# A reordered prologue, attention end and program end, with ten idle products on TensorE, in a transformer block with latent attention and a gated feed-forward part

### What is the reference?

```python
x = x + _L0_attn_ref(_layernorm(x), Wq, Wkv_down, Wk_up, Wv_up, Wout)   # 16 heads of 64, latent of 32, causal
x = x + _L0_ffn_ref(_layernorm(x), gate_w, gate_b, rms_w, w1, b1, w2, b2)

# attention
latent = einsum('bld,dc->blc', x, Wkv_down)
attn   = softmax(where(mask, q . (latent Wk_up) / sqrt(64), -inf))
out    = einsum('bqhd,hdo->bqo', attn . (latent Wv_up), Wout)
# feed-forward: 8 experts of 256 hidden units, all computed, summed, times one gate per token
h   = gelu(einsum('nd,edh->neh', x, w1) + b1)
y   = einsum('neh,ehd->ned', h, w2) + b2
out = (y * norm_g[:, None, None]).sum(axis=1)
```

### Which lines change?

In the prologue, the turning of Wv_up (`turn_small_weights` for v) and the product Wvo (`weights_vo`) move on TensorE from between the first sequence's latents and second sequence's queries to behind the last scores of sequence 0, into other banks; their copies on ScalarE move with them, and the wait for Wvo goes to the first step. ScalarE does one copy of a constant ahead of its first use of PSUM. VectorE takes the first maxima before the low parts of the queries of sequence 1, and normalizes sequence 2 behind the split of the maxima. TensorE does ten products on the identity matrix, whose result nobody reads, once three quarters of the first maxima are there.

At the end of attention, `normalize_chunk(0, 0)` moves on VectorE from the middle of the last but one step to the start of the last; `invert_sums(B - 1)` and `gate_max(0)` move into the first chunk, behind the low parts of hidden blocks 1 and 2; ScalarE makes hidden block 0 before its last copy of the attention output.

At the end of the program, the last chunk's bias, transposes, final product and store are done in two halves, in two banks.

```diff
@@ -216,6 +216,7 @@
         bank_y = SB_[:, 1, :]
         up_banks = [SB_[:, 2, :], SA[:, 0, :], SA[:, 1, :], SA[:, 2, :]]
         sum_banks = [banks[1], banks[0]]
+        last_banks = [bank_y, banks[1]]
         b1_in, gw_in, b2_in = sem("b1_in"), sem("gw_in"), sem("b2_in")
         small_ready, gwh_done, small_done, w_hi_done, w_lo_done = [sem(n_) for n_ in
@@ -332,11 +333,18 @@
                 def chunk_step(c, r, u, more):
+                    if not more:
+                        for n in range(2):
+                            first = c * CT + n * CT // 2
+                            sp.wait_ge(y_done, NC + n)
+                            sp.dma_start(out_tiles[:, first:first + CT // 2, :],
+                                         y[u][:, n * CT // 2:n * CT // 2 + CT // 2, :]).then_inc(stored[u], 16)
+                        return
                     sp.wait_ge(y_done, c + 1)
                     sp.dma_start(out_tiles[:, bass.ds(c * CT, CT), :], y[u][:, :, :]).then_inc(stored[u], 16)
                 chunks(sp, chunk_step)
                 for u in range(2):
-                    sp.wait_ge(stored[u], 16 * (NC // 2))
+                    sp.wait_ge(stored[u], 16 * (NC // 2 + u))
             @block.gpsimd
             def _(pool):
@@ -465,8 +473,9 @@
             @block.scalar
             def _(act):
                 act.dma_start(wlat[:, :], Wkv).then_inc(lat_in, 16)
+                act.wait_ge(zeroed, 7)
+                act.activation(gelu_of_zero[:, :], zero_col[:, :], ACT.Copy)
                 act.wait_ge(k_zeroed, 1)
-                act.wait_ge(zeroed, 7)
                 act.wait_ge(kT_ready, 1)
                 for s in range(2):
                     half = slice(HD * s, HD * s + HD)
@@ -479,7 +488,7 @@
                 def copy_v():
                     act.wait_ge(vT_ready, 1)
-                    act.activation(wvT, SB_[:, 2, H // 2 * C:H * C].rearrange("p (g c) -> p g c", c=C), ACT.Copy).then_inc(v_copied, 1)
+                    act.activation(wvT, banks[1][:, 0:H // 2 * C].rearrange("p (g c) -> p g c", c=C), ACT.Copy).then_inc(v_copied, 1)
                 def copy_A():
                     act.wait_ge(A_ready, 1)
@@ -489,7 +498,7 @@
                 def copy_vo():
                     act.wait_ge(vo_ready, 1)
                     for s in range(2):
-                        ins = act.activation(Wvo[:, s::2, :], SB_[:, s, 0:NG // 2 * D].rearrange("p (t o) -> p t o", o=D), ACT.Copy)
+                        ins = act.activation(Wvo[:, s::2, :], banks[s][:, 0:NG // 2 * D].rearrange("p (t o) -> p t o", o=D), ACT.Copy)
                     ins.then_inc(vo_copied, 1)
                 def copy_xT(b):
@@ -544,16 +553,26 @@
                 copy_xT(0)
                 copy_A()
                 high_latents(0, 0)
-                copy_v()
                 high_queries(0, None)
                 copy_xT(1)
-                copy_vo()
                 high_latents(1, 1)
                 high_queries(1, None)
+                copy_v()
+                copy_vo()
                 def high_x(c, u):
                     act.wait_ge(xT2_ready, c + 1)
                     act.activation(x_hi[u], bank_x(c), ACT.Copy).then_inc(xhi_done, 1)
+
+                def hidden(c, k):
+                    act.wait_ge(up_ready, HC * c + k + 1)
+                    if k >= NH or after(c, 1):
+                        act.wait_ge(down_done, HC * c + k + 1 - NH)
+
+                    act.activation(h_hi[k % NH][:, :], up_banks[k % RU], ACT.Gelu,
+                                   bias=b1_col[:, k:k + 1]).then_inc(hhi_done, 1)
+                    act.activation(hid[k % NH][:, :], up_banks[k % RU], ACT.Gelu,
+                                   bias=b1_col[:, k:k + 1]).then_inc(hid_done, 1)
                 stack_m(0, 0, 0)
@@ -569,8 +588,10 @@
                         exps(i, 3, u)
                         act.activation(gelu_of_zero[:, :], zero_col[:, :], ACT.Gelu)
-                        for t in range(1, NG):
-                            copy_o(i, t)
+                        copy_o(i, 1)
+                        copy_o(i, 2)
+                        hidden(0, 0)
+                        copy_o(i, 3)
                         return
                     exps(i, 0, u)
                     if ahead >= 2:
@@ -602,14 +623,8 @@
                     for k in range(HC):
                         if more and k == 10:
                             high_x(c + 1, 1 - u)
-                        act.wait_ge(up_ready, HC * c + k + 1)
-                        if k >= NH or after(c, 1):
-                            act.wait_ge(down_done, HC * c + k + 1 - NH)
-
-                        act.activation(h_hi[k % NH][:, :], up_banks[k % RU], ACT.Gelu,
-                                       bias=b1_col[:, k:k + 1]).then_inc(hhi_done, 1)
-                        act.activation(hid[k % NH][:, :], up_banks[k % RU], ACT.Gelu,
-                                       bias=b1_col[:, k:k + 1]).then_inc(hid_done, 1)
+                        if k or after(c, 1):
+                            hidden(c, k)
                 chunks(act, chunk_step)
             @block.vector
@@ -776,6 +791,20 @@
                     if after(c, 1):
                         dve.wait_ge(yT_turned, c)
                     dve.tensor_scalar(yT[:, :], sum_banks[u][:, :], b2_col[:, :], None, ALU.add).then_inc(yT_done, 1)
+
+                def last_bias(n):
+                    half = slice(n * CH // 2, n * CH // 2 + CH // 2)
+                    dve.wait_ge(down_done, HC * NC)
+                    dve.wait_ge(yT_turned, NC - 1)
+                    dve.tensor_scalar(yT[:, half], sum_banks[1][:, half], b2_col[:, :], None, ALU.add).then_inc(yT_done, 1)
+
+                def last_finish(n):
+                    dve.wait_ge(yT_turned, NC + n)
+                    for k in range(n * CT // 2, n * CT // 2 + CT // 2):
+                        at = (NC - 1) * CT + k
+                        ins = dve.scalar_tensor_tensor(y[1][:, k, :], last_banks[n][:, k * D:k * D + D], norm[1][:, k:k + 1],
+                                                       X[:, at, :], ALU.mult, ALU.add)
+                    ins.then_inc(y_done, 1)
                 def finish(c, r, u):
                     dve.wait_ge(yT_turned, c + 1)
@@ -818,15 +847,15 @@
                 low_queries(0, None)
                 token_stats(2, FIRST * 2, FIRST)
                 low_latents(1, 1)
-                low_queries(1, None)
-                dve.wait_ge(rstd_done, 2)
-                normalize(2)
                 dve.wait_ge(consts, 3)
                 maxima(0, 0)
+                low_queries(1, None)
                 maxima(0, 1)
                 maxima(0, 2)
                 maxima(0, 3)
                 split_max(0, 0, 0)
+                dve.wait_ge(rstd_done, 2)
+                normalize(2)
                 def step(i, r, u, ahead):
                     if i and AHEAD - 1 + i < B:
@@ -835,6 +864,8 @@
                         chunk_stats(0)
                     if i == B - 4:
                         chunk_aggr(0, 0)
+                    if not ahead:
+                        normalize_chunk(0, 0)
                     if later(i, 1):
                         invert_sums(i - 1)
                     for t in range(NG):
@@ -847,27 +878,25 @@
                             low_queries(i + 2, turn(r, u, 1))
                         if t == 1 and ahead == 1:
                             small_weights()
-                        if t == 2 and ahead == 1:
-                            normalize_chunk(0, 0)
                         if t == 1 and not ahead:
                             low_x(0, 0)
...
                     if i and ahead:
                         residual(i - 1)
-                    if not ahead:
-                        gate_max(0)
                     if ahead:
                         split_max(i + 1, *turn(r, u, 1))
...
                         normalize(i + 3)
                 batches(dve, step)
-                invert_sums(B - 1)
-
                 def chunk_step(c, r, u, more):
                     for k in range(HC):
+                        if k == 2 and not after(c, 1):
+                            invert_sums(B - 1)
+                        if k == 3 and not after(c, 1):
+                            gate_max(0)
                         if k == 2 and after(c, 1):
                             add_bias(c - 1, 1 - u)
                         if more and k == 4:
@@ -891,18 +920,25 @@
                             gate_max(c + 1)
                         low_hidden(c, k)
                 chunks(dve, chunk_step)
-                add_bias(NC - 1, 1)
-                finish(NC - 1, NC // 2 - 1, 1)
+                last_bias(0)
+                last_bias(1)
+                dve.wait_ge(stored[1], 16 * (NC // 2 - 1))
+                dve.wait_ge(norm_done, NC)
+                last_finish(0)
+                last_finish(1)
             @block.tensor
             def _(pe):
                 pe.wait_ge(consts, 1)
```

(35 more changed lines are left out.)

### Where does the old version spend its time?

How to read it: one execution, slowest core, us unless ns; L and a number is a source line. 1 busy time by engine, 2 the same in 40 slices (tenths; PEclk the granted TensorE clock), 3 DMA queues, 4 the chain that set the end, 5 groups by cost and what they waited for, 6 DMA issues and landing times.

```text
span 980.3 us, 26300 instructions
## 1 busy us (share of the span) xinstructions
PE 948.6 (97%) x8870; PEld 788.1 (80%) x8870; DVE 794.8 (81%) x3290; ACT 641.7 (65%) x995; POOL 533.0 (54%) x512
## 2 busy tenths in 40 slices
PE   7799999999999999999999989999999999999997
PEld 6678888888888888888888758888888888888885
DVE  4789999999999999999998856777777777777775
ACT  3255656565565546465555557888888888888886
POOL 2157877878686867768685763333333333333330
PEclk9599999999999999999999999999999999999999
DMA  5455555646465555546454300000000000000000
GB/s 127 111 138 136 150 139 140 158 122 169 120 162 131 131 150 129 145 121 154 110 138 119 100 27 19 12 12 12 11 11 11 11 11 11 11 11 11 11 13 21
DMA packets 80208, 81.43 MB, mean 83 GB/s; under 512 B 12164, under 2 KB 67492, under 8 KB 80100
## 3 DMA queue, kind: packets, MB, share of 16 engines
q1 hardware_dynamic: 71124, 63.23, 24.9%
q10 hardware_dynamic: 8976, 16.81, 7.3%
HBM read 7.64 MB, written 4.19 MB: 12 GB/s over the span
## 4 chain that ended last, share of the span: by engine, by line
PE 74%; DVE 17%; issue 5%; ACT 2%; DMA 1%; SPq 1%; POOL 0%; ACTq 0%; DVEq 0%; POOLq 0%
PE bank L1074 18%; PE scores_q L1067 14%; DVE scores_q L677 9%; PE bank L1003 6%; PE scores_k L1067 5%; PE scores_q L974 4%; PE bank L1014 4%; PE scores_q L977 4%; DVE qmax L677 4%; PE scores_k L987 3%; PE bank L956 3%; PE bank L1022 2%; DVE q_lo L661 2%; PE scores_k L989 2%; PE bank L1032 2%
## 5 line engine op out<-in xcount | busy, mean ns | idle before, releaser
L677 DVE CUSTOM_DVE_ANT_0 scores_q<-scores_q,mask 128x128 f32<-128x128 f32 x1008 | 324.1, 394 | 16.5 <-PE scores_q L974 14.9
L771 DVE TENSOR_TENSOR Qstack<-probs,Qstack 128x512 fp32r<-128x512 f32 x256 | 177.2, 693 | 99.9 <-ACT probs L611 97.7
L542 ACT ACTIVATE probs<-scores_k 128x1536 f32<-128x1536 f32 x126 | 183.0, 1452 | 58.9 <-PE scores_k L989 55.2
L1074 PE MATMUL bank<-Qstack,w_hi 128*128 128x512 f32 x512 | 202.4, 395 | 2.3 <-DVE Qstack L771 2.2
L389 POOL TENSOR_SCALAR_AFFINE_SELECT probs<-probs 128x512 f32<-128x512 f32 x256 | 156.9, 637 | 46.8 <-ACT probs L542 45.3
L609 ACT ACTIVATE Qstack<-scores_q,b_col 128x512 fp32r<-128x512 f32 x192 | 132.2, 688 | 49.2 <-PE scores_q L1067 30.0
L677 DVE DVE_READ_ACCUMULATOR2_ANT qmax<- 128x1 f32 x1024 | 143.8, 140 | 0.7
L532 ACT ACTIVATE O<-bank 128x256 f32<-128x256 f32 x124 | 44.3, 382 | 149.5 <-PE bank L1003 93.4
L611 ACT ACTIVATE probs<-scores_q,b_col 128x512 f32<-128x512 f32 x192 | 130.7, 681 | 0.0
L398 POOL TENSOR_TENSOR probs<-probs 128x512 f32<-128x512 f32 x93 | 117.6, 1278 | 2.6
L1074 PEld LDWEIGHTS bank<-Qstack,w_hi 128*128 128x128 f32 x512 | 96.0, 187 | 27.2 <-issue 2.6
(11 more groups left out here) (165 smaller groups left out, 1936.8 us busy)
## 6 DMA issues: line engine op xcount, KB each, us to landing
Qstack<-q_hi SPq DMA_DIRECT2D x248, 128.0 KB, 3.9
rdb<-rden SPq DMA_DIRECT2D x256, 64.0 KB, 2.0
Qstack<-q_lo ACTq DMA_DIRECT2D x120, 128.0 KB, 4.1
X<-in_L_attn_x_bld SPq DMA_DIRECT2D x16, 256.0 KB, 3.0
out<-probs SPq DMA_DIRECT2D x16, 256.0 KB, 2.3
w_raw<-in_L_ffn_w SPq DMA_DIRECT2D x8, 256.0 KB, 3.1
Qstack<-On SPq DMA_DIRECT2D x8, 128.0 KB, 2.3
probs<-in_L_attn_Wq SPq DMA_DIRECT2D x2, 256.0 KB, 4.3
```

The costliest lines, as they stand in the source:

```text
L542: act.activation(Pr[(NG * u + t) % PR][:, 0:PG], bank[:, :, :].rearrange("p a q -> p (a q)"), ACT.Exp).then_inc(exp_done, 1)
L677: ins = dve.tensor_tensor_reduce(part, part, late, 1.0, MASKED, ALU.add, ALU.max, qmax[:, G * t + j, min(a_, 1):min(a_, 1) + 1])
L771: dve.tensor_tensor(h_lo[k % NH], hid[k % NH], h_hi[k % NH].bitcast(F32), ALU.subtract).then_inc(hlo_done, 1)
L1074: ins = pe.matmul(sum_banks[u][:, :], ws[:, k, :], hs[k % NH], start=(k == 0 and m == 0), stop=(k == HC - 1 and m == 2))
```

### How fast was the old version?

| | |
|---|---|
| time, median of 3 runs (lowest to highest) | 981.9 us (980.73 to 981.93) |
| profiled execution: own time, span | 982.06 us, 980.3 us |
| TensorE matmul busy | 948.6 us, 97% of the span |
| VectorE busy | 794.8 us, 81% |
| ScalarE busy | 641.7 us, 65% |
| GpSimd busy | 533.0 us, 54% |
| mean granted TensorE clock | 0.984 |
| chain that ended last | PE 74%, DVE 17%, issue 5%, ACT 2% |

### Faster or slower?

New time over old: 0.9954, so close to no change.

The changed kernel took 978.14 us (median of 7 runs, 974.47 to 981.25) against 981.9 us before (median of 7, 980.48 to 985.02). The ratio is 0.9954, with a 95% interval of 0.9932 to 0.9976: faster by 0.46%, about 4 us. Timed again later beside other kernels it was 0.9975 (0.9958 to 0.9993) of the kernel before. The profiled execution (976.78 us, span 975.1 us) is 5.2 us shorter in span than the one before (980.3 us), so it is one of the better ones.

The account below looks back on a forecast made before the run. The prediction took TensorE, at 97% of the span, to set the pace. Its terms, 0.9 + 0.5 + 2.2 + 1.7 + 0.5 = 5.8 us, led from 981.9 to 976.1 us, with a range of 973.8 to 979.2.

Parts of the forecast that it names:

- Four normalizations out of the way of the last maxima: End of attention: VectorE's normalizations (4.07 us) move into its wait for row sums, ending TensorE's 2.24 us wait; 2.2 us go.
- Hidden block 0 earlier, reciprocal and gate later: End of attention: block 0 goes ahead of gate and reciprocal on VectorE, ending TensorE's 1.72 us wait; 1.7 us go.
- What is delayed is needed only ten blocks later, so it costs nothing: After attention: gate exponential and last division come later but are needed only ten blocks on; no cost was counted.
- First maxima done 0.9 us earlier: Prologue: Wv_up's turning moves behind the first scores, so VectorE starts the maxima sooner and ends about 0.9 us earlier.
- Idle products, some 2.5 us, and a clock gain of about 1 us less their delay: Prologue: ten products take some 2.5 us at half clock; earlier clock return gives about 1 us, 0.5 after their delay.
- The forecast for the prologue as a whole: Prologue: 0.9 us from earlier maxima plus 0.5 us from the clock gain less the products' delay.
- The end of the program: Program end: the last bias, 0.75 us alone, is done in halves overlapping transposes and final products; about 0.5 us saved.
- The sum: Whole kernel: savings of 0.9 + 0.5 + 2.2 + 1.7 + 0.5 = 5.8 us.
- the slow case: Prologue: half clock persists, first transpose is 2 us late, waits return behind exponentials or masks; about 984 us, slower chance 0.02.

### Why the prediction held in direction and range, and which of its steps failed

By the traces the main cause of the measured gain is the reordered end of attention, and it is worth its full size only in executions in which TensorE's clock stays at 2.4 GHz there. In the two profiled executions, before and after, the stretch from the last but one split of the maxima to the first product of the down projection shrank from 38.37 to 34.13 us (a split is the step of VectorE right behind the transpose of a sequence's maxima), 4.2 of the 5.2 us by which the whole span shrank. Made alone, with TensorE kept busy by thirteen unread products near the end of attention, this part took the kernel to 0.9958 of its time (0.9940 to 0.9975), as much as the whole change with the same thirteen products in the same comparison (0.9953, 0.9935 to 0.9972). The whole change without them stood at 0.9954 (0.9932 to 0.9976) and, timed again, at 0.9975 (0.9958 to 0.9993). Made alone without them, it took it to 0.9986 (0.9967 to 1.0005), and its profiled execution ran at half clock from 556 to about 563 us. The intervals with and without the products overlap, and the old order with the products was not run. So the times alone don't prove the role of the clock. The two profiled executions of the changed kernel carry it: the same program took 17.02 us between the last two splits with the clock up and 18.99 us with it down.

Point by point:

- **Four normalizations out of the way of the last maxima, 2.2 us.** The mechanism was right: 19.20 us became 17.02 us between the last two splits. That the 2.2 us simply "go" was the failing step. The moved normalizations are in seven profiled executions, of six kernels, and the wait of 2.24 us for the maxima is gone in all of them. In four executions the clock was up in that step, and the gap was 17.02, 17.03, 17.04 and 17.91 us (the last with the old prologue and the unread products); in three it was at half there, and the gap was 19.0 to 19.1 us, hardly shorter than the 19.20 before. Moved alone, the normalizations brought nothing that could be measured (1.0001, 0.9987 to 1.0015). That the old wait for VectorE used to hide such a fall is likely from these gaps, but no trace of the old order shows a fall in just that step, so it is argued and not shown.
- **Hidden block 0 earlier, reciprocal and gate later, 1.7 us.** The wait of 1.72 us in front of the first down product is gone in the trace, and the stretch that ends there shrank by 2.06 us. The wait is there, at 1.72 us, in all three executions with the old order of gate, reciprocal and block 0, and gone in all six with the new one. In three of these six the clock fell near 575 us, and the stretch took 18.71 to 18.87 us instead of 17.11, so that most of the gain was lost.
- **What is delayed is needed only ten blocks later, so it costs nothing.** Wrong by 1.1 us. The gate's exponential on GpSimd now starts later against the rest, the last division follows it, and that division met VectorE's low part of a hidden block, which took 2.17 us instead of 0.69; TensorE waited 0.85 us for it. The time from the first down product to the last bias grew from 387.75 to 388.85 us. The delayed values were in time; the collision of the two engines was what cost. All nine profiled executions bear it out: in the three with the old order this low part took 1.08 us, TensorE didn't wait for it, and the time from the first down product to the last bias was 387.68 to 387.75 us; in the six with the new order it took 1.84 to 2.71 us, TensorE waited 0.52 to 1.39 us, and that time was 388.47 to 389.37 us. In the changed kernel the division ended at 592.21 us and the low part 0.55 us behind it, at 592.76; both operands of this subtraction are in SBUF. The Trainium skill, SBUF — State Buffer, says under "Who interferes with whom", of the port pair that VectorE and GpSimd share, that a VectorE operation with two inputs in SBUF contends with a GpSimd operation that reads SBUF, and that the one issued first holds the pair. The trace agrees, with 2.17 us for 0.69.
- **First maxima done 0.9 us earlier.** Not borne out. With the new prologue and without the idle products the first split came at 36.09 us, 0.34 us earlier than before, and in the kernel with only the normalizations moved, which has the old prologue, it came at 36.09 us too.
- **Idle products, some 2.5 us, and a clock gain of about 1 us less their delay.** Mis-sized: they take 4.22 us. The row that I priced them from, 2.05 us for "x16", holds sixteen instructions, and these are eight products: each of them shows as two. Ten are twenty instructions. They pushed the first split from 36.43 to 38.67 us, and in three other executions with them it came at 36.88, 37.45 and 39.45 us. The clock did come back at 38 us, was down again by 42, and by the third split the loss had turned into a lead of 0.55 us. The forecast for the prologue as a whole, 1.4 us, was not met: alone it took the kernel to 1.0001 of its time (0.9989 to 1.0014). Without the products the changed kernel took 0.9994 (0.9976 to 1.0013) of the kernel before, which overlaps with both timings of the changed kernel; what the products are worth stays open.
- **The end of the program, 0.5 us.** Measured 0.70 us less from the bias to the end: the two transposes and two final products of the first half run beside the second half, and the last store is half as large. All four executions with the halves took 4.6 us here and all five without 5.4 us; this part was not timed alone.

The sum was 5.8 us. The profiled execution shows 5.2 us, the median 3.8 us, and a second timing 3.0 us (980.82 against 983.81). The same program, timed nineteen times in all, ran between 974.5 and 985.7 us. Its two traces show where such differences lie: the second was 2.0 us longer between the last two splits and 1.6 us longer in the stretch after, both with a fall of the clock, and 2.3 us longer from split 2 to split 30, with the clock at 1.00 and no change of the program there; up to split 2 it was 2.2 us shorter. So the clock near the end of attention is one cause of the spread and not the only one; what sets the rest stays open.

That the measured 978.14 us fell inside the forecast range of 973.8 to 979.2 is in part luck. The term for the prologue failed, the normalizations held in some executions only, the collision was left out, and the second timing, 980.82 us, lies outside the range. The fear behind the slow case was that the waits would return behind exponentials or masks; what the traces show instead is products at half speed.

### What carries over to other kernels?

Where TensorE is busy for 97% of the span and a wait is taken away, look at the clock in the windows around it: as here, half clock can take the place of the wait in some executions, and one trace that doesn't show it proves little. Before pricing filler work from a row, count how many instructions one call makes. When work is put off to a place with slack, ask which engine it will then run beside.

### What did the hardware show that I had not expected?

The granted clock falls in one execution and not in the next of the same program, with the same work before it. Two windows show the stretch just before the place. The first is from the changed kernel's first trace, which kept its clock:

```profile
552.00:555.00 3.00, 2.70 (x17) 2.13 (x17) 3.00 (x21) 1.45 (x1) 0.00 (x0) 1.00 0.32 87
```

The second is from its second trace, which was at 0.50 from about 555 us on:

```profile
552.00:555.00 3.00, 2.82 (x18) 2.25 (x17) 3.00 (x23) 1.33 (x1) 0.00 (x0) 1.00 0.32 87
```

TensorE was busy for 2.70 of 3 us where the clock stayed up and for 2.82 where it fell. With the thirteen unread products it was busy for 3.00 of the 3 us from 553 us on and 3.96 of the next 4, and the clock stayed up in both traces taken of kernels with them. Of the five traces with the moved normalizations and without these products three fell there, so two traces are a sign and no proof that the products hold the clock. The Trainium skill, TensorE: Matmul & The Clock Gate, section "What's actually happening", says that activity is judged in windows that run freely and don't restart with a kernel, so that the moment of a change differs from run to run. The two traces of the changed kernel are in line with it, at 0.50 from about 555 us in one and at 1.00 throughout this stretch in the other; that this is why only one of them fell isn't shown.

Where VectorE's low part of a hidden block, 0.69 us by itself, met GpSimd's last division of 2.4 us, it ended 0.55 us behind the division's end in all nine profiled executions, whenever it had begun: 2.71 us long where it began 0.23 us behind the division's start, and 1.08 us where it began 1.87 us behind.

At half clock a fall of some 7 us cost 2.0 us in the step it fell in (18.99 us for 17.02); the exponentials on ScalarE took 1.45 us each at either clock.
